# A decoder's recurrent stage: the turns of its four groups in one row, with the work around them placed between the turns

## The chip, the core and the metric

The kernel runs on one core of one Trainium2 chip. The metric is the device time of one execution in microseconds (us), the median of the runs shown. In the text PE is TensorE (matmuls), DVE is VectorE, ACT is ScalarE and POOL is GpSimd.

## What is computed

The reference is a decoder of twelve sublayers on `x` of 16 members x 100 tokens x 128 channels. Each sublayer adds its result to the stream `X`. The change touches only the first, a recurrence with data-dependent decay. Cut to that:

```python
y = layernorm(x)                                    # per token, no gain
xx = shift(y) - y                                   # token before, minus token
m = tanh((y + xx * maa_x) @ maa_w1)                 # 128 columns, four sets of 32
xw, xk, xv, xr = (y + xx * (maa_f + m_f @ maa_w2_f) for f in "wkvr")
r, k, v = xr @ W_r, xk @ W_k, xv @ W_v              # 8 heads of 16
w = exp(-exp(decay + tanh(xw @ decay_w1) @ decay_w2))
def step(S, ins):                                   # S: 16 x 16 per head
    kv = k_t[:, None] * v_t[None, :]
    y_t = r_t @ (S + u[:, None] * kv)
    return w_t[:, None] * S + kv, y_t
x = x + (layernorm(scan(step)) * ln_g + ln_b) @ W_o
```

## The kernel before

The members are worked in 4 groups (`GROUPS`) of 4 (`U`), so a group is 400 token columns (`TOK`), with the 128 channels on the partitions. `rwkv_stage` holds one program for each engine; they meet through semaphores alone, and each engine executes its own list strictly in order. Each program is a hardware loop over the 4 groups (`Fori`), so a group is finished before the next begins, with nothing of two groups side by side. Every tile exists once, except the three that alternate inside the turns.

A group has three parts.

- **Preparation** (L305 to L332). VectorE takes the statistics of `X`, GpSimd raises the variance to the power -1/2 (`norm.power`, L174), VectorE normalises (L180), TensorE turns the rows into columns (L366), VectorE copies them to `x1` (L310) and forms `xx` and `xxx`. Then come the two low-rank products `maa_w1` (L369) and four times `maa_w2` (L372) with a tanh on ScalarE (L419) between them, VectorE's four mixes (L317, L321), and TensorE's projections for decay, receptance `r`, key `k` and value `v` (L376 to L380). ScalarE makes the decay by two exponentials (L423, L425). The bonus term `alpha_v`, which is a token's own key and value, goes over L327, L386 and L331.
- **Sixteen turns** (L335 to L343 on VectorE), one for each value column j of a head. TensorE spreads value column j over the key rows (L393, into PSUM); VectorE multiplies it with the keys (L337, `kv`), and runs the recurrence over all 400 columns in one scan instruction (L342, `state`); GpSimd multiplies by the receptance (L297, `rs`); TensorE sums over the rows of a head into `y_ps` (L399). `kv`, `state` and `rs` have two buffers each, so turn j waits for what turn j-2 left.
- **Completion** (L344 to L357): copy of `y_ps`, turn to rows, addition of the bonus term, statistics, GpSimd's power, normalisation, turn back, gain and bias (L355), output projection `w_o` (L411), addition to `X`.

VectorE's turn, which the change takes apart:

```python
nc.vector.tensor_tensor(kv[b][:, :, 1:T + 1], bank[4 + b]..., kT[:, :, :], ALU.mult)
dve.drain()
if j >= 2:
    dve.wait_ge(rs_ready.sem, rs_ready.at(g, j - 2))
nc.vector.tensor_tensor_scan(state[b]..., decay..., kv[b]..., 0.0, ALU.mult, ALU.add)
```

The first input of L337 lies in PSUM and the second in SBUF. Both inputs of the scan L342 lie in SBUF, and so do both inputs of the state product L297. A `drain` lets the engine's earlier instruction end before the next begins. After this stage a barrier of all engines stands before the next one (`L_self`), which the change does not touch.

## Time and profile before

| | us |
|---|---|
| median of 3 runs | 5155.01 (5140.62 to 5156.73) |
| the profiled execution, its own time | 5163.53 |
| its span, first to last instruction | 5161.7 |
| busy in it: PE / DVE / ACT / POOL | 4133.4 / 2878.9 / 1730.3 / 972.8 |
| the stage that is changed, first memset to last addition | 289.23 |
| mean granted TensorE clock, whole span | 0.847 of full |

The span is the time between the first and the last instruction of the profiled execution. "Busy" is the summed duration of an engine's instructions. Weight loads are counted apart from the matmuls that they overlap. A timeline row gives start, length, engine, line and operation, the tile written and the tiles read, and at its end how long the engine stood idle before and what released it. A length in such a row runs from the start of the instruction to its end, so a hold-up inside the instruction is part of it. A row of a stretch gives its bounds and length, then the busy us and the number of instructions of PE, PE's weight loads, DVE, ACT and POOL, then the granted clock, the share of the DMA engines and GB/s. The granted clock is 1.00 at TensorE's upper level, 2.4 GHz, and 0.50 at its lower one, 1.2 GHz.

### The profile page before, as it was taken

The page shows a single profiled execution, that of the slowest core. Times are in us where ns is not written, and L with a number is a line of the kernel's source. Part 1 is how long each engine was busy: PE and PEld are TensorE (multiplying, and loading weights), DVE is VectorE, ACT ScalarE, POOL GpSimd, SP SyncE. Part 2 cuts the span into 40 slices and gives each one's busy share as a digit, 9 for nine tenths or more (in the row PEclk, how much of TensorE's full clock was granted, in tenths as well). Part 3 has the DMA queues.
Part 4 walks back from the last instruction along what each step waited for, and adds up shares of the span by engine and source line. Part 5 has one row for each costly group of instructions (what it writes and reads, how often), then busy time and mean ns, then how long its engine had stood idle before and what let it go on. Part 6 is the DMA issues. An engine that isn't in the chain of part 4 may idle for free. (4 is left out here: it accounts for less than half of the span.)

```text
span 5161.7 us, 73567 instructions
## 1 busy us (share of the span) xinstructions
PE 4133.4 (80%) x24668; PEld 2151.3 (42%) x24668; DVE 2878.9 (56%) x7056; ACT 1730.3 (34%) x2563; POOL 972.8 (19%) x915
## 2 busy tenths in 40 slices
PE   5668699999986669999978877883568799999962
PEld 2234344444444434444434556441234344444431
DVE  5566565656645546666544444336345566665646
ACT  0034244444442215545532210221144244444420
POOL 1236321221200111111022000000035222222100
PEclk8789699999997759999965786885689699999985
DMA  1000000000000110000000000210000000000000
GB/s 38 0 6 1 21 8 7 9 6 6 6 18 5 12 21 11 11 11 11 5 19 1 3 2 0 55 44 5 12 7 1 23 7 9 6 6 9 3 7 6
DMA packets 112827, 56.37 MB, mean 11 GB/s; under 512 B 102686, under 2 KB 108126, under 8 KB 111582
## 3 DMA queue, kind: packets, MB, share of 16 engines
q1 hardware_dynamic: 112606, 53.59, 4.4%
q8 instruction: 118, 1.93, 0.2%
q14 instruction: 103, 0.84, 0.1%
HBM read 51.06 MB, written 1.98 MB: 10 GB/s over the span
## 5 line engine op out<-in xcount | busy, mean ns | idle before, releaser
L1707 DVE TENSOR_REDUCE L_cross_score_max_parts<-L_cross_scores 128x1 f32<-128x512 f32 (+1 forms) x1344 | 814.9, 652 | 527.3 <-PE L_cross_scores L1853 518.8
L1966 ACT ACTIVATE L_cross_expsT<-L_cross_scoresT 128x800 f32<-128x800 f32 x768 | 608.7, 835 | 739.1 <-PE L_cross_scoresT L1868 738.9
L1868 PE MATMUL L_cross_scoresT<-L_cross_q,L_cross_keys 64*128 64x400 f32 x3072 | 619.8, 513 | 22.2 <-DMA L_cross_q<-L_cross_max_by_tile 22.2
L1877 PE MATMUL L_cross_attended<-L_cross_expsT,L_cross_z 128*64 128x400 f32 x3072 | 605.2, 515 | 0.0
L2223 DVE TENSOR_REDUCE L_cross_score_max_parts<-L_cross_scores 128x1 f32<-128x512 f32 (+1 forms) x672 | 409.9, 652 | 215.9 <-PE L_cross_scores L2325 210.0
L1853 PE MATMUL L_cross_scores<-L_cross_keys_half,L_cross_q_half 64*128 64x512 f16 (+1 forms) x1344 | 341.8, 381 | 44.0 <-DVE L_cross_score_max_parts L1707 36.7
L2458 ACT ACTIVATE L_cross_expsT<-L_cross_scoresT 128x800 f32<-128x800 f32 x352 | 275.6, 834 | 287.9 <-PE L_cross_scoresT L2340 287.9
L1868 PEld LDWEIGHTS L_cross_scoresT<-L_cross_q,L_cross_keys 64*128 64x128 f32 x3072 | 286.4, 190 | 163.6 <-issue 50.2
L1877 PEld LDWEIGHTS L_cross_attended<-L_cross_expsT,L_cross_z 128*64 128x64 f32 x3072 | 187.3, 136 | 227.9 <-issue 186.9
L1853 PEld LDWEIGHTS L_cross_scores<-L_cross_keys_half,L_cross_q_half 64*128 64x128 f16 x1344 | 92.0, 94 | 454.8 <-DVE L_cross_score_max_parts L1707 316.8
L2337 PE MATMUL L_cross_scoresT<-L_cross_q,L_cross_keys 32*128 32x400 f32 x1536 | 190.1, 565 | 32.0 <-DMA L_cross_max_row<-L_cross_max_flat 12.2
L2325 PE MATMUL L_cross_scores<-L_cross_keys_half,L_cross_q_half 64*128 64x512 f16 (+1 forms) x672 | 194.8, 396 | 11.4 <-DVE L_cross_score_max_parts L2223 9.5
L174 POOL TENSOR_TENSOR L_cross_x_norm_rstd<-L_cross_x_norm_var_eps,_cross_x_norm_minus_half 100x1 f32<-100x1 f32 x48 | 26.8, 559 | 935.0 <-DVE L_cross_x_norm_var_eps L147 935.0
L2350 PE MATMUL L_cross_attended<-L_cross_expsT,L_cross_v 128*17 128x200 f32 x2816 | 155.7, 339 | 0.0
L2325 PEld LDWEIGHTS L_cross_scores<-L_cross_keys_half,L_cross_q_half 64*128 64x128 f16 x672 | 51.6, 94 | 195.7 <-DVE L_cross_score_max_parts L2223 148.2
L1665 POOL TENSOR_TENSOR L_cross_q_half<-L_cross_q,const 128x400 f16<-128x400 f32 x64 | 54.6, 854 | 413.3 <-ACT L_cross_q L1957 413.3
L926 POOL TENSOR_TENSOR L_self_probs<-L_self_probs,const 100x800 f32<-100x800 f32 x64 | 122.6, 1916 | 9.4 <-issue 0.4
L924 POOL TENSOR_TENSOR L_self_probs<-L_self_probs,L_self_prob_inv 100x800 f32<-100x800 f32 x64 | 98.9, 1545 | 125.2 <-DVE L_self_prob_inv L967 125.0
L1667 POOL TENSOR_TENSOR L_cross_keys_half<-L_cross_keys,const 128x512 f16<-128x512 f32 x96 | 99.8, 1041 | 115.6 <-ACT L_cross_keys L1959 115.6
L957 DVE TENSOR_REDUCE L_self_score_max<-L_self_scores 100x8 f32<-100x800 f32 x64 | 63.2, 987 | 80.9 <-PE L_self_scores L1066 80.9
L1066 PE MATMUL L_self_scores<-L_self_keys,L_self_xT 128*100 128x400 f32 x256 | 107.3, 545 | 0.0
L3832 PE MATMUL L_bits_bank<-const,L_bits_h 100*128 100x100 f32 x128 | 25.5, 380 | 100.2 <-DVE L_bits_h L3738 100.2
(637 smaller groups left out, 7103.0 us busy)
## 6 DMA issues: line engine op xcount, KB each, us to landing
L_cross_ctx<-ctx_rows SPq DMA_DIRECT2D x48, 352.0 KB
L_cross_ctxT<-ctx_cols SPq DMA_DIRECT2D x32, 361.0 KB, 4.1
weights<-L_self_weights_in SPq DMA_DIRECT2D x2, 1218.0 KB, 6.8
weights<-L_experts_weights_in SPq DMA_DIRECT2D x1, 2306.5 KB, 8.7
weights<-L_cross_weights_in SPq DMA_DIRECT2D x2, 1153.0 KB, 5.4
weights<-L_experts_weights_in SPq DMA_DIRECT2D x1, 2199.0 KB, 8.7
weights<-L_rwkv_weights_in SPq DMA_DIRECT2D x1, 1700.5 KB, 14.1
weights<-L_mlp_weights_in SPq DMA_DIRECT2D x2, 643.5 KB, 3.7
```

Source lines behind the costliest of these rows:

```text
L926: nc.gpsimd.tensor_tensor(p[b][:, :, :], p[b][:, :, :], mask, ALU.mult).then_inc(probs_ready.sem, 1)
L1066: last = nc.tensor.matmul(s_ps[N % 2][0:T, b, 0:4 * T], xT[g % 2][:, 0, tokens(n // 2)], keys[g % 2][:, h:h + 4, tokens(n // 2)], start=Tr ...
L1707: nc.vector.tensor_reduce(top3[:, at, k:k + 1], s_ps[s][:, 0:width], AX.X, ALU.max).then_inc(s_read.sem, 1)
L1853: nc.tensor.matmul(s_ps[s][:, 0:width], q16[i][on, tile_cut(tile)], keys16[i][on, PIECES[k]], start=True, stop=True).then_inc(s_made.sem, 1)
L1868: last = nc.tensor.matmul(t_ps[n % 2][:, s, 0:GROUP], keys[i][on, c * 128:(c + 1) * 128], q[i][on, f * GROUP:(f + 1) * GROUP], start=True, ...
L1877: last = nc.tensor.matmul(o_ps[64 * s:64 * s + 64, 0:GROUP], z[i][:, c, 0, :], p[n % 4][:, s, :], start=(c == 0), stop=(c == STEPS_UNIT - 1))
L1966: nc.scalar.activation(p[n % 4][:, :, :], t_ps[n % 2][:, :, 0:GROUP], ACT.Exp, scale=scale).then_inc(exp_done.sem, 1)
L2223: nc.vector.tensor_reduce(top3[:, at, k:k + 1], s_ps[s][:, 0:width], AX.X, ALU.max).then_inc(s_read.sem, 1)
L2325: nc.tensor.matmul(s_ps[s][:, 0:width], q16[i % 2][on, cut], keys16[i % 2][on, CUTS[k]], start=True, stop=True).then_inc(s_made.sem, 1)
L2337: nc.tensor.matmul(t_ps[:, r, 0:BLOCK], keys[i % 3][lane(r), n * 128:(n + 1) * 128], q[i % 3][lane(r), :, :].rearrange("p a t -> p (a t)") ...
L2350: last = nc.tensor.matmul(o_ps[32 * r:32 * r + PAIR_ROWS, two], v[i % 3][:, n, 2 * r + t, :], exps(i, n)[:, r, two], start=(n == 0 and t = ...
L2458: last = nc.scalar.activation(dst[0:m, 2 * half:2 * half + 2, :], t_ps[0:m, 2 * half:2 * half + 2, 0:BLOCK], ACT.Exp, scale=scale)
```

## The change

The four hardware loops are replaced by one written-out row of 64 turns (`SLOTS`), turn J being value column j = J mod 16 of group g = J div 16. On each engine the row has 16 further steps at its end, without turns, for the completion of the last group. Between the turns of group g stand the preparation of group g+1 (`after`), the completion of group g-1 (`before`) and the statistics of group g+2 (`after2`), each step at a fixed j. Group 0 is prepared ahead of the row.

- The key product goes to GpSimd. It cannot read the spread values where they are, in PSUM, so ScalarE first copies them to SBUF (`v_spread`, a new tile in two buffers). In each turn GpSimd executes the key product of turn J and then the state product of turn J-1. VectorE keeps the scan.
- The normalisation and three kinds of copies go from VectorE to ScalarE. For that GpSimd makes two more small products of 4 elements after each power (`scales`, the negative mean times the scale).
- The four low-rank products use two PSUM banks in two halves, not four banks at once: the second half (`second_lora(g, 1)`) waits until the first half is mixed.
- `decay`, `rT`, `kT`, `alpha_v` and the mixed input of the values have two buffers, and there is a second set of norm tiles. TensorE's sum over the heads runs 3 turns behind (`LATER`), before 2.

```diff
+    SLOTS, LATER = GROUPS * HS6, 3
     with Stage(core, name, GROUPS) as st:
...
+        def around(J):
+
+            g, j = divmod(J, HS6)
+            return j, g, 1 <= g <= GROUPS, g + 1 < GROUPS, g + 2 < GROUPS
...
         @block.gpsimd
         def _(pool):
+            nc.gpsimd.memset(minus_one[:, :], -1.0)
             norm.constants(pool)
-            with pool.Fori(0, GROUPS) as g:
-                norm.power(pool, g, 0)
-                for j in range(HS6):
-                    pool.wait_ge(state_ready.sem, state_ready.at(g, j))
-                    if j >= 2:
-                        pool.wait_ge(y_made.sem, y_made.at(g, j - 2))
-                    nc.gpsimd.tensor_tensor(rs[j % 2][:, :, :], rT[:, :, :], state[j % 2][:, :, 0:T], ALU.mult).then_inc(rs_ready.sem, 1)
-                norm.power(pool, g, 1)
+            norm_y.constants(pool)
+
+            def scales(of, i, g, applied):
+
+                if g >= 1:
+                    pool.wait_ge(applied.sem, applied.at(g - 1))
+                pool.wait_ge(of.var_ready.sem, of.var_ready.at(g))
+                nc.gpsimd.tensor_tensor(of.rstd[:, :], of.var[:, :], of.half[:, :], ALU.pow)
+                nc.gpsimd.tensor_tensor(minus_mean[i][:, :], of.mv[:, :, 0], minus_one[:, :], ALU.mult)
+                pool.drain()
+                nc.gpsimd.tensor_tensor(offset[i][:, :], minus_mean[i][:, :], of.rstd[:, :], ALU.mult).then_inc(of.rstd_ready.sem, 1)
+
+            def times_receptance(J):
+                pool.wait_ge(state_ready.sem, state_ready.at(0, J))
+                if J >= 2:
+                    pool.wait_ge(y_made.sem, y_made.at(0, J - 2))
+                nc.gpsimd.tensor_tensor(rs[J % 2][:, :, :], rT[J // HS6 % 2][:, :, :], state[J % 2][:, :, 0:T], ALU.mult).then_inc(rs_ready.sem, 1)
+
+            for g in range(2):
+                scales(norm, 0, g, xn_ready)
+            for J in range(SLOTS + HS6):
+                j, g, before, after, after2 = around(J)
+                if J < SLOTS:
+                    if j == 0:
+                        pool.wait_ge(rk_ready.sem, rk_ready.at(g))
+                    pool.wait_ge(v_copied.sem, v_copied.at(0, J))
+                    if J >= 2:
+                        pool.wait_ge(state_ready.sem, state_ready.at(0, J - 2))
+                    nc.gpsimd.tensor_tensor(kv[J % 2][:, :, 1:T + 1], vs[J % 2][:, :, :], kT[g % 2][:, :, :], ALU.mult).then_inc(kv_ready.sem, 1)
+                if 1 <= J <= SLOTS:
+                    times_receptance(J - 1)
+                if before and j == 6:
+                    scales(norm_y, 1, g - 1, yn_ready)
+                if after2 and j == 15:
+                    scales(norm, 0, g + 2, xn_ready)
...
+            def mix(g, f):
+                dst = xv[g % 2][:, :, :] if f == 2 else mixed[:, f, :, :]
+                dve.wait_ge(lora_made.sem, lora_made.at(g, f // 2))
+                nc.vector.scalar_tensor_tensor(dst, by_member(bank[2 + f % 2][:, 0:TOK]), w("maa")[:, f:f + 1], xx[:, :, :], ALU.add, ALU.mult)
                 dve.drain()
-                for f in range(4):
-                    last = nc.vector.tensor_tensor(mixed[:, f, :, :], mixed[:, f, :, :], x1[:, :, 1:T + 1], ALU.add)
-                last.then_inc(mixed_ready.sem, 1)
-                dve.wait_ge(proj_made.sem, proj_made.at(g))
-                nc.vector.tensor_copy(rT[:, :, :], bank[6][:, 0:TOK].rearrange("p (u t) -> p u t", u=U))
-                nc.vector.tensor_copy(kT[:, :, :], bank[7][:, 0:TOK].rearrange("p (u t) -> p u t", u=U))
+                last = nc.vector.tensor_tensor(dst, dst, x1[:, :, 1:T + 1], ALU.add)
+                if f % 2 == 1:
+                    last.then_inc(mixed_ready.sem, 1)
...
-                for j in range(HS6):
-                    b = j % 2
-                    dve.wait_ge(v_made.sem, v_made.at(g, j))
-                    nc.vector.tensor_tensor(kv[b][:, :, 1:T + 1], bank[4 + b][:, 0:TOK].rearrange("p (u t) -> p u t", u=U),
-                                            kT[:, :, :], ALU.mult).then_inc(kv_ready.sem, 1)
-                    dve.drain()
...
+            statistics(0)
+            shift(0)
+            statistics(1)
+            for f in range(4):
+                mix(0, f)
+            bonus(0)
+            for J in range(SLOTS + HS6):
+                j, g, before, after, after2 = around(J)
+                if J < SLOTS:
+                    if j == 0:
+                        dve.wait_ge(decay_ready.sem, decay_ready.at(g))
+                    dve.wait_ge(kv_ready.sem, kv_ready.at(0, J))
+                    if J >= 2:
+                        dve.wait_ge(rs_ready.sem, rs_ready.at(0, J - 2))
+                    nc.vector.tensor_tensor_scan(flat(state[J % 2][:, :, :]), flat(decay[g % 2][:, :, :]), flat(kv[J % 2][:, :, :]),
+                                                 0.0, ALU.mult, ALU.add).then_inc(state_ready.sem, 1)
+                    if j == 0:
+                        own_values(g)
+                if after:
+                    if j == 2:
+                        shift(g + 1)
+                    elif j in (5, 6, 8, 9):
+                        mix(g + 1, (5, 6, 8, 9).index(j))
+                    elif j == 12:
+                        bonus(g + 1)
+                if before:
+                    if j == 3:
+                        add_past(g - 1)
+                    elif j == 4:
+                        statistics_y(g - 1)
+                    elif j == 10:
+                        add_output(g - 1)
+                if after2 and j == 13:
+                    statistics(g + 2)
...
+            for J in range(SLOTS + HS6):
+                j, g, before, after, after2 = around(J)
+                if J < SLOTS:
+                    if J >= 2:
+                        pe.wait_ge(v_copied.sem, v_copied.at(0, J - 2))
+                    nc.tensor.matmul(v_ps[J % 2][:, 0:TOK], w("wv_spread")[:, j * C:(j + 1) * C], flat(xv[g % 2][:, :, :]), start=True, stop=True).then_inc(v_made.sem, 1)
+                c = J - LATER
+                if 0 <= c < SLOTS:
+                    pe.wait_ge(rs_ready.sem, rs_ready.at(0, c))
...
+                if before:
+                    if j == 4:
+                        turn_y(g - 1)
+                    elif j == 8:
+                        turn_yn(g - 1)
+                    elif j == 10:
+                        project_out(g - 1)
+                if after:
+                    if j == 1:
+                        turn_x(g + 1)
+                    elif j == 5:
+                        first_lora(g + 1)
+                    elif j == 6:
+                        second_lora(g + 1, 0)
+                    elif j == 9:
+                        second_lora(g + 1, 1)
+                    elif j == 12:
+                        project(g + 1)
+                    elif j == 13:
+                        decay_lora(g + 1)
+                    elif j == 15:
+                        own_weights(g + 1)
...
+            for J in range(SLOTS + HS6):
+                j, g, before, after, after2 = around(J)
+                if J < SLOTS:
+                    act.wait_ge(v_made.sem, v_made.at(0, J))
+                    if J >= 2:
+                        act.wait_ge(kv_ready.sem, kv_ready.at(0, J - 2))
+                    nc.scalar.copy(vs[J % 2][:, :, :], by_member(v_ps[J % 2][:, 0:TOK])).then_inc(v_copied.sem, 1)
+                if before:
+                    if j == 3:
+                        copy_y(g - 1)
+                    elif j == 7:
+                        normalise_y(g - 1)
+                    elif j == 9:
+                        copy_yn(g - 1)
+                if after:
+                    if j == 1:
+                        copy_x(g + 1)
+                    elif j == 5:
+                        first_tanh(g + 1)
+                    elif j == 12:
+                        take_projections(g + 1)
+                    elif j == 13:
+                        decays(g + 1)
+                if after2 and j == 15:
+                    normalise_x(g + 2)
```


Three places of the built program, as its rows stand. In them a name ends in its buffer's number where numbers are shown, and `waits` names the semaphores. **GpSimd, before:** the start of a group's loop, its power and the first two state products.

```order
L174 TENSOR_TENSOR L0_rwkv_norm_rstd<-L0_rwkv_norm_var_eps,L0_rwkv_norm_minus_half 100x4 [waits norm_var_ready]
L294 ISA
L297 TENSOR_TENSOR L0_rwkv_rs0<-L0_rwkv_rT,L0_rwkv_state0 128x400 [waits state_ready]
L294 REGISTER_ALU
L297 TENSOR_TENSOR L0_rwkv_rs1<-L0_rwkv_rT,L0_rwkv_state1 128x400 [waits state_ready]
```

**GpSimd, now:** the passage from group 0 to group 1, turns 14 to 17.

```order
L341 TENSOR_TENSOR L0_rwkv_kv0<-L0_rwkv_v_spread0,L0_rwkv_kT0 128x4x100 [waits state_ready,v_copied]
L329 TENSOR_TENSOR L0_rwkv_rs1<-L0_rwkv_rT0,L0_rwkv_state1 128x400 [waits y_made,state_ready]
L341 TENSOR_TENSOR L0_rwkv_kv1<-L0_rwkv_v_spread1,L0_rwkv_kT0 128x4x100 [waits state_ready,v_copied]
L329 TENSOR_TENSOR L0_rwkv_rs0<-L0_rwkv_rT0,L0_rwkv_state0 128x400 [waits y_made,state_ready]
L320 TENSOR_TENSOR L0_rwkv_norm_rstd<-L0_rwkv_norm_var_eps,L0_rwkv_norm_minus_half 100x4 [waits norm_var_ready,xn_ready]
L321 TENSOR_TENSOR L0_rwkv_minus_mean0<-L0_rwkv_norm_mean_var,L0_rwkv_minus_one 100x4
L323 TENSOR_TENSOR L0_rwkv_minus_mean_rstd0<-L0_rwkv_minus_mean0,L0_rwkv_norm_rstd 100x4
L341 TENSOR_TENSOR L0_rwkv_kv0<-L0_rwkv_v_spread0,L0_rwkv_kT1 128x4x100 [waits state_ready,v_copied,rk_ready]
L329 TENSOR_TENSOR L0_rwkv_rs1<-L0_rwkv_rT0,L0_rwkv_state1 128x400 [waits y_made,state_ready]
L341 TENSOR_TENSOR L0_rwkv_kv1<-L0_rwkv_v_spread1,L0_rwkv_kT1 128x4x100 [waits state_ready,v_copied]
```

Each state product now has a key product ahead of it, and the three small operations for group 2 stand between the last turn of group 0 and the first key product of group 1; the last state product of group 0 stands behind that key product.

**ScalarE, before:** the whole list of a group's loop.

```order
L419 ACTIVATE L_rwkv_mT<-L_rwkv_bank 128x400 [waits m_made]
L421 ACTIVATE L_rwkv_dT<-L_rwkv_bank 64x400 [waits proj_made]
L423 ACTIVATE L_rwkv_exp_ww<-L_rwkv_bank,weights 128x400 [waits ww_made]
L425 ACTIVATE L_rwkv_decay<-L_rwkv_exp_ww 128x4x100
L417 REGISTER_ALU
```

**ScalarE, now:** from turn 12 to turn 15 of group 0, up to what stands ahead of the copy for turn 16; `v_spread` is the copy that the key product reads, `xn` the normalised group 2.

```order
L580 ACTIVATE L_rwkv_dT<-L_rwkv_bank 64x400 [waits proj_made]
L581 COPY L_rwkv_rT<-L_rwkv_bank 128x400
L582 COPY L_rwkv_kT<-L_rwkv_bank 128x400
L610 COPY L_rwkv_v_spread<-L_rwkv_bank 128x400 [waits kv_ready,v_made]
L586 ACTIVATE L_rwkv_exp_ww<-L_rwkv_bank,weights 128x400 [waits ww_made]
L588 ACTIVATE L_rwkv_decay<-L_rwkv_exp_ww 128x4x100
L610 COPY L_rwkv_v_spread<-L_rwkv_bank 128x400 [waits kv_ready,v_made] x2
L559 ACTIVATE L_rwkv_xn<-X,L_rwkv_minus_mean_rstd,L_rwkv_norm_rstd 100x128 [waits norm_rstd_ready,xT_made]
L559 ACTIVATE L_rwkv_xn<-X,L_rwkv_minus_mean_rstd,L_rwkv_norm_rstd 100x128 x3
```

Four kinds of work are new on the engine, and the copies of the spread values stand in one queue with all of them. The four instructions of `xn` wait for GpSimd's three small operations and stand ahead of the copy for turn 16.

**TensorE, before:** the projections and what follows in a group's loop, up to the bonus product.

```order
L376 MATMUL L_rwkv_bank<-L_rwkv_mixed,weights 64x400 [waits mixed_ready]
L377 MATMUL L_rwkv_bank<-L_rwkv_mixed,weights 128x400
L378 MATMUL L_rwkv_bank<-L_rwkv_mixed,weights 128x400
L380 MATMUL L_rwkv_bank<-weights,L_rwkv_mixed 100x128 x4
L383 MATMUL L_rwkv_bank<-L_rwkv_dT,weights 128x400 [waits d_ready]
L386 MATMUL L_rwkv_bank<-const,L_rwkv_ruk 100x8 [waits ruk_ready]
```

**TensorE, now:** turns 12 and 13 of group 0 (L517 spreads a value column, L525 sums over the heads, L469 to L473 are the projections for group 1).

```order
L517 MATMUL L_rwkv_bank<-L_rwkv_mixed_v,weights 128x400 [waits v_copied]
L525 MATMUL L_rwkv_bank<-L_rwkv_rs,const 128x400 [waits rs_ready]
L469 MATMUL L_rwkv_bank<-L_rwkv_mixed,weights 64x400 [waits mixed_ready]
L470 MATMUL L_rwkv_bank<-L_rwkv_mixed,weights 128x400
L471 MATMUL L_rwkv_bank<-L_rwkv_mixed,weights 128x400
L473 MATMUL L_rwkv_bank<-weights,L_rwkv_mixed_v 100x128 x4
L517 MATMUL L_rwkv_bank<-L_rwkv_mixed_v,weights 128x400 [waits v_copied]
L525 MATMUL L_rwkv_bank<-L_rwkv_rs,const 128x400 [waits rs_ready]
L478 MATMUL L_rwkv_bank<-L_rwkv_dT,weights 128x400 [waits d_ready]
```

The projections stand between two turns. The spread value for turn 13 stands behind them.

## Rows read from the trace of the kernel before

**Rows 1.** Stretches: turns, preparation, completion, whole stage. Columns: section on the profile.
```profile
44.20:74.40 30.20, 24.90 (x60) 10.13 (x59) 28.69 (x32) 0.00 (x0) 14.48 (x15) 0.97 0.00 1
...
87.00:115.50 28.50, 16.70 (x41) 8.46 (x42) 11.13 (x30) 3.42 (x5) 1.01 (x1) 0.62 0.00 0
...
288.80:301.40 12.60, 4.60 (x19) 3.00 (x18) 5.37 (x20) 0.00 (x0) 1.97 (x2) 0.75 0.00 1
12.17:301.40 289.23, 185.84 (x472) 86.31 (x472) 180.86 (x328) 13.66 (x20) 69.92 (x73) 0.81 0.02 7
```

**Rows 2.** Timeline, group 0, one turn: start us, us, engine, line, operation.
```profile
47.76 0.83 PE L393 MATMUL L_rwkv_bank<-L_rwkv_mixed,weights 128*128 128x400 f32 x2
47.86 0.96 POOL L297 TENSOR_TENSOR L_rwkv_rs<-L_rwkv_rT,L_rwkv_state 128x400 f32<-128x400 f32 x1 [0.93 <-DVE L_rwkv_state L342]
48.34 1.34 DVE L342 TENSOR_TENSOR_SCAN L_rwkv_state<-L_rwkv_decay,L_rwkv_kv 128x404 f32<-128x404 f32 x1
48.88 0.94 PE L399 MATMUL L_rwkv_bank<-L_rwkv_rs,const 128*128 128x400 f32 x2 [0.29 <-POOL L_rwkv_rs L297]
49.60 0.54 DVE L337 TENSOR_TENSOR L_rwkv_kv<-L_rwkv_bank,L_rwkv_kT 128x400 f32<-128x400 f32 x1
49.76 0.96 POOL L297 TENSOR_TENSOR L_rwkv_rs<-L_rwkv_rT,L_rwkv_state 128x400 f32<-128x400 f32 x1 [0.94 <-DVE L_rwkv_state L342]
```

**Rows 3.** Timeline, group 0, the first scan and the first state product.
```profile
44.88 1.00 DVE L342 TENSOR_TENSOR_SCAN L_rwkv_state<-L_rwkv_decay,L_rwkv_kv 128x404 f32<-128x404 f32 x1
45.96 0.96 POOL L297 TENSOR_TENSOR L_rwkv_rs<-L_rwkv_rT,L_rwkv_state 128x400 f32<-128x400 f32 x1 [27.29 <-DVE L_rwkv_state L342]
```

**Rows 4.** Timeline, group 0, preparation of a group.
```profile
18.71 1.12 DVE L180 TENSOR_SCALAR L_rwkv_xn<-X,L_rwkv_norm_mean_var,L_rwkv_norm_rstd 100x128 f32 x4 [1.12 <-POOL L_rwkv_norm_rstd L174]
...
22.16 0.64 DVE L314 SCALAR_TENSOR_TENSOR L_rwkv_xxx<-L_rwkv_xx,weights,L_rwkv_x_shifted 128x400 f32<-128x400 f32 x1
...
29.90 2.26 DVE L317 SCALAR_TENSOR_TENSOR L_rwkv_mixed<-L_rwkv_bank,weights,L_rwkv_xx 128x400 f32<-128x400 f32 x4 [7.11 <-PE L_rwkv_bank L372]
32.23 2.03 DVE L321 TENSOR_TENSOR L_rwkv_mixed<-L_rwkv_mixed,L_rwkv_x_shifted 128x400 f32<-128x400 f32 x4
34.31 1.59 PE L376 MATMUL L_rwkv_bank<-L_rwkv_mixed,weights 128*64 128x400 f32 x2 [4.46 <-DVE L_rwkv_mixed L321]
...
39.90 0.57 DVE L324 COPY L_rwkv_rT<-L_rwkv_bank 128x400 f32<-128x400 f32 x1 [5.64 <-PE L_rwkv_bank L380]
...
42.50 3.89 PE L393 MATMUL L_rwkv_bank<-L_rwkv_mixed,weights 128*128 128x400 f32 x6
```

**Rows 5.** Timeline, last group, from the last state product to the last addition.
```profile
288.81 0.96 POOL L297 TENSOR_TENSOR L_rwkv_rs<-L_rwkv_rT,L_rwkv_state 128x400 f32<-128x400 f32 x1 [0.93 <-DVE L_rwkv_state L342]
...
300.71 0.69 DVE L357 TENSOR_TENSOR X<-X,L_rwkv_bank 100x512 f32 x1 [2.12 <-PE L_rwkv_bank L411]
```

**Rows 6.** Timeline of the next stage: the same normalisation split over GpSimd and ScalarE.
```profile
303.36 1.01 POOL L911 TENSOR_TENSOR L_self_norm_rstd<-L_self_norm_var_eps,L_self_norm_minus_half 100x4 f32<-100x4 f32 x1 [1.55 <-DVE L_self_norm_var_eps L147]
303.92 2.05 ACT L1140 COPY L_self_wk_wq<-L_self_scores 128x512 f32<-128x512 f32 x4 [46.60 <-PE L_self_scores L1013]
...
304.68 0.20 POOL L914 TENSOR_TENSOR L_self_minus_mean_rstd<-L_self_minus_mean,L_self_norm_rstd 100x4 f32<-100x4 f32 x1
305.83 1.66 ACT L1121 ACTIVATE Z<-X,L_self_minus_mean_rstd,L_self_norm_rstd 100x128 f32<-100x128 f32 x4
...
315.42 0.68 DVE L942 TENSOR_TENSOR Z<-Y,weights 100x512 f32<-100x512 f32 x1
315.59 1.38 POOL L911 TENSOR_TENSOR L_self_norm_rstd<-L_self_norm_var_eps,L_self_norm_minus_half 100x4 f32<-100x4 f32 x1 [4.90 <-DVE L_self_norm_var_eps L147]
```

**Rows 7.** GpSimd's groups by line: a 128x400 product, contiguous.
```profile
L3109 POOL TENSOR_TENSOR L_gqa_keys_apart<-L_gqa_kT,const 128x400 f32<-128x400 f32 x16 | 13.5, 854 | 11.3 <-DVE L_gqa_kT L3151 11.3
```

**Rows 8.** Stretches of 4 us at the end of group 0's turns.
```profile
72.00:76.00 4.00, 2.08 (x6) 0.59 (x4) 2.27 (x3) 0.00 (x0) 1.93 (x2) 1.00 0.00 0
76.00:80.00 4.00, 1.05 (x6) 0.40 (x4) 2.68 (x13) 0.00 (x0) 0.00 (x0) 0.99 0.00 0
```

212 lines of the change are left out of this document (131 added, 81 removed).

## Prediction

> **What bounds the kernel now.** I began with the stretches. The recurrent stage takes 289.23 us of the span, and in it VectorE is busy for 180.86 and TensorE for 185.84 [rows 1]. A group falls into three parts, of which the rows show one each: turns of 30.20 us, in which VectorE works for 28.69; a preparation of 28.50 us, in which it works for 11.13; and a completion of 12.60 us, in which it works for 5.37. So outside the turns, some 41 us of a group's 71, the engines wait for one another one after the other, and that is time which neighbouring groups could fill.
>
> Then the timeline of a turn [rows 2]. State products start at 47.86 and 49.76: a turn is 1.90 us. The rows say what makes it up. The scan starts at 48.34, while GpSimd's product runs to 48.82, and takes 1.34 us. The first scan of a group, beside which GpSimd stands still, takes 1.00 [rows 3]. From 48.82 to the scan's end at 49.68 is 0.86, about one undisturbed scan. The scan has waited inside its row for GpSimd. The key product beside it, with one input in PSUM, takes 0.54 although GpSimd's product starts within it. The reverse is in the next stage [rows 6]: a power of 1.01 us on GpSimd takes 1.38 when a VectorE product with two SBUF inputs (315.42 to 316.10) is under way at its start, and ends 0.87 after that product. So **a GpSimd product and a VectorE instruction with two SBUF inputs exclude each other**, and a turn is one state product plus one scan: 0.96 + 0.86 + the handovers of 0.08.
>
> **The change, part by part.** Times are from the profiled execution, 5163.53 us, of which the span is 5161.7; it lies 8.5 us above the median of 5155.01, so I sum differences and take them off either.
>
> (a) *Start to the first key product.* Before, the stage starts at 12.17, and its first key product stands at about 44.2, its own 0.54 and a drain ahead of the first scan at 44.88 [rows 3]. Added on this path: two small products and a drain after the power, 304.88 - 304.37 = 0.5; normalisation on ScalarE, 1.66 against 1.12, 0.5 [rows 4, 6]; one more handover each way as the low-rank products go in two halves, 0.3 (the four products and the mixes, 2.26 and 2.03, were in sequence already: VectorE's idle 7.11 ahead of the first mix ends with them [rows 4]); and the copy of the spread values, 2.05 / 4 = 0.5, with its handover. Together 2.0: 34.0 us to the first key product.
>
> (b) *64 turns.* The key product moves to the engine that the scan excludes. Each turn is then two GpSimd products and one scan, none beside another. Upper end: the old turn plus a product, 1.90 + 0.97 = 2.87. Lower end: the scan after a release, 0.86, one product in full, 0.96, and one that has waited for the scan and so starts 0.14 ahead (0.87 for 1.01, above), 0.83: 2.65. A contiguous product of this size takes 0.854 [rows 7], which would take another 0.1 off; the key product writes into rows of 101, so I take the rows' 0.96. The lower end holds if the scan, which is waiting when GpSimd ends one product, goes ahead of GpSimd's next. I take 2.70, near it, as the scan waits longest in every turn: 172.8 us. What VectorE is relieved of, 0.54 a turn, gives nothing back.
>
> On arbitration the Trainium skill ("SBUF — State Buffer", section "Who interferes with whom") says that the order of issue decides who blocks, which speaks for 2.65: the sum below would be 3 us less. Against the move altogether speaks "GPSIMD Engine Reference" (section "Performance versus the Vector engine"), with about 2.6 cycles an element for a two-input product against 1 on VectorE; at its 1.2 GHz that is an estimated 0.87 us for 400 columns. The trace has 0.96, and the sum with 0.87 would be 12 us lower, two products in each of 64 turns.
>
> (c) *GpSimd's small operations within the row:* three for the completed groups 0 to 2, two for the statistics of groups 2 and 3, each 303.36 to 304.88 = 1.5 us [rows 6]. A scan may run beside part of them. Between 0.6 and 1.5 each, 1.2 taken: 6 us.
>
> (d) *VectorE's other instructions with two SBUF inputs* for groups 1 to 3: the difference, `xxx` (0.64), four second halves of the mixes (2.03 for four), the bonus (0.64) [rows 4]: 3.9 us a group with the difference at some 0.6, 11.7 in all, each of which holds GpSimd off. All else of VectorE (mixes from PSUM, statistics, additions) lies beside GpSimd's products, which leave it about 1.9 us in each turn; the longest such step, statistics, is the 1.55 that GpSimd idles ahead of the power in rows 6. Its cost is nothing while GpSimd bounds the turn.
>
> (e) *ScalarE's queue at two passages between groups.* The four instructions of the normalised group (1.66) can only follow GpSimd's power, and the copy of the spread values for the next turn is queued behind them (0.5). The next key product waits for the copy, and the last state product stands behind that: 1.66 + 0.5 + 0.15 = 2.3 us in which GpSimd has nothing. Groups 2 and 3 alone have it: 4.6 us.
>
> (f) *TensorE's queue in front of the spread values.* The projections take from 34.31 to 39.9, 5.5 us, mostly at the lower clock level [rows 4]. Ahead of them in the queue is a sum over the heads, 0.9, and behind them the spread for turn 13; on ScalarE a tanh and two copies, 1.5, stand before that turn's copy, 0.5. With handovers 8.6 us after the state product that starts it, where two turns, 5.4, are available: 3.2 late. At the upper level a spread takes 0.83 against 3.89 / 3 = 1.30 [rows 2, 4], so the projections about 3.5, and the delay is 1.2. The low-rank halves add between 0 and 1.6. Per group 0.5 to 5, 2.5 taken: 7.5 us for three groups.
>
> (g) *End.* The last state product, 1.0, then the completion, which before took 301.40 - 289.77 = 11.6 [rows 5] and gains the 1.0 of (a): 13.6.
>
> Sum: 34.0 + 172.8 + 6 + 11.7 + 4.6 + 7.5 + 13.6 = **250 us against 289, 39 us less.** Everything after the stage's barrier stays. With all lower ends (2.65; 3; 1.5) it is 238, 51 less; with all upper ends (2.87; 7.5; 15) it is 270, 19 less. From the median: **5116 us**, between 5104 and 5136; from the profiled execution, 5124.5.
>
> **The rivals.**
>
> *TensorE becomes the bound, at its lower level.* In the preparation of group 1 its mean clock is 0.62 of full [rows 1]; here too it may not be dense enough. Then a spread and a sum are 1.30 each, 2.6 of the turn, and between the turns stand per group 16.7 us of preparation and 4.6 of completion [rows 1]. 64 x 2.6 + 3 x 21.3 = 230 us in place of the 203 of (b) to (f): 11 less than before, about **5144**. Against it: in the turn of 2.7 us TensorE would have 1.77 at the upper level, 0.66 of the time; the stretch 72 to 76, with 2.08 of 4 busy, still has a clock of 1.00, and the low clock of the next preparation comes only behind a stretch with 1.05 of 4 [rows 8, 1]. The delays at the passages are of that kind, so single dips are likely, the whole row is not. Chance 0.08.
>
> *The exclusion does not bind* (the 1.34 has another cause). A turn is then GpSimd's two products, 1.93, and (d) costs nothing: 49 + 12 us less again, of which TensorE's delays, with less cover, take back some 10. About **5065**. Against it stand both directions of the same reading. Chance 0.04.
>
> *Every change of owner costs both sides their start again*, where I let the waiting side start within its row. A product then counts as 1.33 (0.96 and the 0.37 by which the power grew) and a scan as its row's 1.34: a turn of 4.0, 64 x 1.3 = 83 us more than (b), **5199, slower than before**. This decides from a turn of 2.70 + 39 / 64 = 3.3 us upward. For it: the scan's row does say 1.34 [rows 2]. Against it: 0.86 after the release is less than an undisturbed 1.00, so the start is not paid twice. Chance 0.05, with a part for a queue that I have read too kindly.
>
> *The groups do not overlap as written*, since one late step holds all engines in order. If each of the three inner groups loses another 8 us at its mixes and projections, the gain is 15: **5140**. VectorE's list has no step that waits for the other group's last turn; chance 0.07.
>
> **How the numbers follow.** The forecast has 0.76. A measurement of this kernel can tell 0.3% from no change, 15.5 us, so "faster" is below 5139.5. The forecast and the second rival are faster, and half of the fourth; nearly all of the first rival and the other half are within; the third is slower, with 0.01 of the first. Faster 0.84, within 0.10, slower 0.06. The range holds 8 in 10 with the bounds above and the scatter of the runs (5140.62 to 5156.73): 5094 to 5141.
>
> **What would show it.** In the changed profile: scans and state products at a mean distance of 2.6 to 2.9 us (3.3 or more: third rival; 1.9: second); GpSimd's rows longer than 0.96 where it waited for a scan; GpSimd idle for some 2.3 us at the two passages, released by `v_spread`; gaps at turn 13 of groups 0 to 2; the granted clock of the row near 1.00 with dips (0.5 throughout: first rival); a stage of 238 to 270 us. It would be wrong in its main step if the stage were shorter than 230 with turns under 2.4.

## The result and the profile after

The changed kernel takes **5074.12 us** (median of 4, 5070.53 to 5078.31) beside 5152.16 of the kernel before (4 runs, 5140.62 to 5156.73): ratio **0.9856, 95% interval [0.9841, 0.9871]**. That is 78 us less, where 39 were forecast, and below the range of 5094 to 5141. The profiled execution took 5072.28 us, its span is 5070.5.

Below are three stretches of it, with the columns as in [rows 1]: the whole stage to the next stage's start, the row of turns from the first key product to the end of the last state product, and the end.

```profile
12.19:254.79 242.60, 163.80 (x472) 81.56 (x472) 153.34 (x213) 62.18 (x133) 177.47 (x155) 0.89 0.02 9
48.12:240.34 192.22, 140.89 (x413) 69.67 (x412) 140.80 (x165) 50.90 (x110) 173.10 (x143) 0.91 0.00 1
240.34:254.79 14.45, 5.75 (x18) 3.48 (x18) 3.10 (x14) 2.82 (x6) 1.38 (x3) 0.50 0.00 1
```

GpSimd's instructions cover 173.10 us of the row's 192.22. A part of that is waiting inside its rows, as the next lines show: a plain turn of 2.60 us has 0.96 of one product and 0.82 of another that are GpSimd's own work. So it is the chain of GpSimd's two products and VectorE's scan that bounds the turn, as the prediction had it. The timeline of a plain turn in group 3:

```profile
228.02 1.72 POOL L341 TENSOR_TENSOR L_rwkv_kv<-L_rwkv_v_spread,L_rwkv_kT 128x400 f32<-128x400 f32 x1
...
229.70 0.96 POOL L329 TENSOR_TENSOR L_rwkv_rs<-L_rwkv_rT,L_rwkv_state 128x400 f32<-128x400 f32 x1
229.78 1.74 DVE L416 TENSOR_TENSOR_SCAN L_rwkv_state<-L_rwkv_decay,L_rwkv_kv 128x404 f32<-128x404 f32 x1 [0.86 <-POOL L_rwkv_kv L341]
...
230.62 1.72 POOL L341 TENSOR_TENSOR L_rwkv_kv<-L_rwkv_v_spread,L_rwkv_kT 128x400 f32<-128x400 f32 x1
```

Read it against [rows 2]. The scan waits inside its row for the state product, which ends at 230.66, and ends 0.86 later, at 231.52. The key product waits inside its row for the scan and ends 0.82 after it, at 232.34. A turn is 0.96 + 0.86 + 0.82 less overlaps, 2.60 us, against 1.90 before.

The start, ahead of group 0's first key product:

```profile
18.86 0.20 POOL L323 TENSOR_TENSOR L_rwkv_minus_mean_rstd<-L_rwkv_minus_mean,L_rwkv_norm_rstd 100x4 f32<-100x4 f32 x1
19.14 1.28 ACT L559 ACT_TABLE_LOAD   x1 [19.14 <-POOL L_rwkv_minus_mean_rstd L323]
20.44 1.65 ACT L559 ACTIVATE L_rwkv_xn<-X,L_rwkv_minus_mean_rstd,L_rwkv_norm_rstd 100x128 f32<-100x128 f32 x4
```

And the first passage between groups, first GpSimd's rows, then ScalarE's. GpSimd's next key product needs the copy of the spread values, and that copy stands behind ScalarE's normalisation:

```profile
90.24 0.96 POOL L329 TENSOR_TENSOR L_rwkv_rs<-L_rwkv_rT,L_rwkv_state 128x400 f32<-128x400 f32 x1
91.16 1.70 POOL L320 TENSOR_TENSOR L_rwkv_norm_rstd<-L_rwkv_norm_var_eps,L_rwkv_norm_minus_half 100x4 f32<-100x4 f32 x1
...
95.92 1.03 POOL L341 TENSOR_TENSOR L_rwkv_kv<-L_rwkv_v_spread,L_rwkv_kT 128x400 f32<-128x400 f32 x1 [2.56 <-issue]
96.91 0.96 POOL L329 TENSOR_TENSOR L_rwkv_rs<-L_rwkv_rT,L_rwkv_state 128x400 f32<-128x400 f32 x1
...
93.77 1.65 ACT L559 ACTIVATE L_rwkv_xn<-X,L_rwkv_minus_mean_rstd,L_rwkv_norm_rstd 100x128 f32<-100x128 f32 x4 [6.96 <-POOL L_rwkv_minus_mean_rstd L323]
95.33 0.85 ACT L610 COPY L_rwkv_v_spread<-L_rwkv_bank 128x400 f32<-128x400 f32 x2
```

The profile puts GpSimd's 2.56 us down to "issue" and not to the copy. That the copy was what it waited for is read from the times: the first of the two copies begins at 95.33 and takes just under 0.5 us, and the key product begins at 95.92.

Now the part that the prediction left out. From the start of one stage's loads to the next's, the two profiled executions differ by:

| stretch | before | after | difference |
|---|---|---|---|
| recurrent stage | 289.5 | 242.6 | -46.9 |
| first cross attention stage | 912.8 | 886.6 | -26.2 |
| all other stages | 3947.3 | 3929.1 | -18.2 |

So the profiled executions differ by 44 us outside of the stage, but the one of before lies 11 us above its median. In the medians of the runs, with the stage and 14.0 us (12.2 ahead of it, 1.8 around the span) taken off, what stands outside is 4848.7 before and 4817.5 after: 31 us less, in code that the change does not touch. So the excess over the forecast is 8 us in the stage and 31 outside.

The first cross attention stage (`L0_cross`) works two members in each pass of a hardware loop, in seven passes. The stretches of one pass, member by member, first of before, then of after:

```profile
740.02:797.79 57.77, 54.32 (x315) 25.07 (x311) 32.85 (x81) 25.55 (x36) 12.10 (x10) 1.00 0.04 8
797.79:850.86 53.07, 50.91 (x285) 23.73 (x287) 32.54 (x80) 20.55 (x29) 12.06 (x11) 0.97 0.03 7
```

```profile
746.46:799.17 52.71, 51.40 (x299) 24.01 (x297) 32.68 (x80) 22.59 (x33) 12.00 (x11) 1.00 0.03 7
799.17:852.55 53.38, 52.06 (x303) 24.30 (x301) 32.78 (x80) 23.26 (x33) 12.09 (x10) 1.00 0.03 7
```

The same work, some 600 matmuls, takes 110.84 us before and 106.09 after. Six passes follow on a jump back of the loop. In before they take 110.82 us on average (109.2 to 112.4), which is 4.7 more than 106.1. The timeline of before, where VectorE's list goes from one pass to the next:

```profile
792.20 0.29 DVE L142 BATCH_NORM_STATS2 L_cross_x_norm_stats<-Y 100x6 f32 x1 [3.05 <-issue]
...
794.40 0.15 DVE L147 TENSOR_SCALAR L_cross_x_norm_var_eps<-L_cross_x_norm_mean_var 100x1 f32<-100x1 f32 x1 [1.65 <-issue]
...
797.68 2.48 DVE L1707 TENSOR_REDUCE L_cross_score_max_parts<-L_cross_scores 128x1 f32<-128x512 f32 x4
...
798.42 0.39 PE L1853 MATMUL L_cross_scores<-L_cross_keys_half,L_cross_q_half 64*128 64x512 f16 x1 [2.73 <-DVE L_cross_score_max_parts L1707]
```

and its stretches of 2 us behind that:

```profile
798.00:800.00 2.00, 1.36 (x6) 0.53 (x8) 2.00 (x4) 0.00 (x0) 2.00 (x1) 1.00 0.00 0
800.00:802.00 2.00, 2.00 (x10) 0.61 (x8) 1.09 (x3) 0.00 (x0) 1.62 (x3) 0.54 0.00 0
802.00:804.00 2.00, 2.00 (x10) 0.98 (x8) 1.29 (x2) 0.47 (x1) 2.00 (x2) 0.61 0.00 0
```

VectorE stands idle for 3.05 and 1.65 us with nothing to wait for ("issue"), its maxima come late, TensorE waits 2.73 us for them, and then its clock is granted at 0.54 and 0.61 for some 4 us. In the changed kernel the same row reads:

```profile
848.54 0.29 DVE L142 BATCH_NORM_STATS2 L_cross_x_norm_stats<-Y 100x6 f32 x1 [0.24 <-issue]
```

Here TensorE waits at most 0.2 us for the maxima, and the clock stays at 1.00. In what follows, "the gap" is this idle time of VectorE behind the jump. The expectations of the first eight experiments were written before I saw it, and take the outside time for a matter of the clock and of when the stages start.

### The profile page after: what moved, and what is told of

The parts are those of the page before. It is cut to its first block and busy times, and to the rows that moved or that the text cites. A ratio compares the mean times of both kernels' runs of the same rounds, so it can differ in the third digit from the quotient of the medians.

```text
span 5070.5 us, 73544 instructions
## 1 busy us (share of the span) xinstructions
PE 4081.5 (80%) x24668; PEld 2129.9 (42%) x24668; DVE 2850.2 (56%) x6941; ACT 1777.1 (35%) x2676; POOL 1078.9 (21%) x997
## 5 line engine op out<-in xcount | busy, mean ns | idle before, releaser
L2528 PE MATMUL L_cross_scores<-L_cross_keys_half,L_cross_q_half 64*128 64x512 f16 (+1 forms) x672 | 194.8, 393 | 11.5 <-DVE L_cross_score_max_parts L2426 9.5
L416 DVE TENSOR_TENSOR_SCAN L_rwkv_state<-L_rwkv_decay,L_rwkv_kv 128x404 f32<-128x404 f32 x64 | 103.5, 1618 | 45.0 <-POOL L_rwkv_kv L341 44.9
L341 POOL TENSOR_TENSOR L_rwkv_kv<-L_rwkv_v_spread,L_rwkv_kT 128x400 f32<-128x400 f32 x64 | 100.6, 1572 | 34.4 <-ACT L_rwkv_v_spread L610 29.1
```

The lines of the kernel that those rows point to most:

```text
L416: nc.vector.tensor_tensor_scan(flat(state[J % 2][:, :, :]), flat(decay[g % 2][:, :, :]), flat(kv[J % 2][:, :, :]), 0.0, ALU.mult, ALU.add) ...
L2528: nc.tensor.matmul(s_ps[s][:, 0:width], q16[i % 2][on, cut], keys16[i % 2][on, CUTS[k]], start=True, stop=True).then_inc(s_made.sem, 1)
```

## The experiments

All times are medians, with the kernel before beside them on the same chip (5144.68 to 5145.93, 17 to 19 runs each time). The runs of one kernel spread over 8 to 27 us. "Outside" is the median less the profile's stage and 14.0. The pauses of experiments 3, 4, 7 and 8 are made so:

```python
pause = st.sb("pause", [128, 2048])                    # "pause of n", ahead of the first statistics
for _ in range(n):
    nc.vector.memset(pause[:, :], 0.0); dve.drain()    # 2.30 us from one to the next
```

### 1. Key product on VectorE in the row

```diff
-                    nc.gpsimd.tensor_tensor(kv[J % 2][:, :, 1:T + 1], vs[J % 2][:, :, :], kT[g % 2][:, :, :], ALU.mult).then_inc(kv_ready.sem, 1)
...
-                    dve.wait_ge(kv_ready.sem, kv_ready.at(0, J))
+                    dve.wait_ge(v_made.sem, v_made.at(0, J))
+                    nc.vector.tensor_tensor(kv[J % 2][:, :, 1:T + 1], by_member(v_ps[J % 2][:, 0:TOK]), kT[g % 2][:, :, :], ALU.mult).then_inc(kv_ready.sem, 1)
+                    dve.drain()
```

(ScalarE's copies and their waits go; TensorE's sum moves to two turns behind the spread.)

> The row of 64 turns as in the change, but the key product stays on VectorE and reads PSUM, with no copy of the spread values; the sum over the heads runs 2 turns behind. Exclusion theory (a GpSimd product and a VectorE instruction with two SBUF inputs exclude each other, and nothing else sets the turn): plain turns go back from 2.60 to 1.90 us, but VectorE is then full, so the preparation and completion between the turns (about 13 us of VectorE a group) lie on the path: stage of about 205 to 220 us against the 242.6 of the change, some 30 less. Rival (the move of the key product is what lets the groups overlap, VectorE being the bound otherwise): stage of 240 us or more. For the time outside the stage: if it depends on when the later stages start, it may be anything between the 4828 of the change's profile and the 4872 of the one before; if it belongs to the change's program, it stays at 4828.

Measured: 5083.96 us, ratio 0.9887 [0.9862, 0.9912]; stage 233.6, between the two theories (205 to 220, and 240 or more); outside 4836.4. Plain turns fell to 1.90 as expected, but a group still has distances of 4.4 to 8.3 us between state products:

```profile
70.49 0.63 DVE L363 SCALAR_TENSOR_TENSOR L_rwkv_mixed_v<-L_rwkv_bank,weights,L_rwkv_xx 128x400 f32<-128x400 f32 x1 [1.52 <-PE L_rwkv_bank L458]
...
73.43 0.96 POOL L328 TENSOR_TENSOR L_rwkv_rs<-L_rwkv_rT,L_rwkv_state 128x400 f32<-128x400 f32 x1 [3.42 <-DVE L_rwkv_state L412]
```

VectorE's list meets a mix before TensorE has its operand, and the next key product and scan stand behind it. The longest distances are of the same kind: 5.47 us of waiting for such an operand, and 4.95 for ScalarE's copy of the keys ahead of the bonus. The table of slots was made for turns of 2.60. The stage is 9 us shorter than the change's, and the whole kernel is 10 us longer: the first sign that something outside moves on its own.

### 2. Key product on GpSimd in the old loop

```diff
-                    nc.vector.tensor_tensor(kv[b][:, :, 1:T + 1], bank[4 + b][:, 0:TOK].rearrange("p (u t) -> p u t", u=U),
-                                            kT[:, :, :], ALU.mult).then_inc(kv_ready.sem, 1)
+                        nc.gpsimd.tensor_tensor(kv[i % 2][:, :, 1:T + 1], vs[i % 2][:, :, :], kT[:, :, :], ALU.mult).then_inc(kv_ready.sem, 1)
```

(ScalarE's copy of the spread values comes in, and GpSimd's product of turn i stands ahead of the state product of turn i-1, as in the change.)

> The kernel before, with its loop over the groups, and only the key product moved to GpSimd, with ScalarE's copy of the spread values. Exclusion theory: a turn goes from 1.90 to 2.60, as in the change, 64 x 0.70 = 45 us, and each group's first product waits about 1 us more: the stage takes 335 to 342 us against 289.5. Rival (GpSimd's own rate and not the exclusion sets the turn): two products of 0.96 are 1.92 a turn, the stage stays at 290 to 295.

Measured: 5215.46 us, ratio 1.0143 [1.0122, 1.0164]; stage 340.6, which is 51 more than before, at turns of 2.60:

```profile
62.29 1.72 POOL L299 TENSOR_TENSOR L_rwkv_kv<-L_rwkv_v_spread,L_rwkv_kT 128x400 f32<-128x400 f32 x1
...
63.97 0.96 POOL L305 TENSOR_TENSOR L_rwkv_rs<-L_rwkv_rT,L_rwkv_state 128x400 f32<-128x400 f32 x1
64.04 1.74 DVE L347 TENSOR_TENSOR_SCAN L_rwkv_state<-L_rwkv_decay,L_rwkv_kv 128x404 f32<-128x404 f32 x1 [0.86 <-POOL L_rwkv_kv L299]
```

So the move of the key product is a loss in the old loop; the gain of the change comes from the row, in which the groups overlap.

### 3 and 4. Pauses: 22 writes in the change, 5 in the kernel before

> The change, with 22 memsets on a scratch tile ahead of VectorE's first statistics, a pause that should be some 47 us (45 to 50), so that every later stage starts about when it did before the change. Start-time theory (what the stages behind the changed one take depends on when they start, through the granted clock): the first cross stage goes back from 886.6 toward 912.8 and the time outside the stage from 4828 toward 4872, total 5140 to 5165. Program theory (it belongs to the code as built): outside stays at 4828, total 5074 + 47 = 5121. Chance theory (each execution falls differently): the profile can show either, and the timed runs scatter by 20 us or more.

> The kernel before with 5 such memsets, a pause of about 10 us. Start-time theory: the total moves by something other than 10 us, as the first cross stage meets the clock differently: 5125 to 5175, not 5165 by rule. Program and chance theory: total 5152 + 10 = 5162.

Measured: the change with 49.5 us of pause takes 5140.68, ratio 0.9996 [0.9985, 1.0007], outside 4834.6. The kernel before with 12 us of pause takes 5129.23, ratio 0.9975 [0.9961, 0.9989], **less than without it**: outside 4813.7. The first total lies in the range of the start-time theory (5140 to 5165), but not for its reason: the first cross stage took 883.9 and did not go back toward 912.8, while the last one (`L3_cross`, the same code further on) took 905.4 for the change's 891.6. The single runs spread over 27 and 22 us, so these two alone do not rule out chance. A longer stage that makes the kernel shorter speaks against a time that belongs to the old and the new stage as such; it does not show what it belongs to.

### 5. Experiment 1 with its steps retimed

```diff
-                    elif j in (5, 6, 8, 9):
+                    if j in (6, 7, 10, 10):
...
-                if after2 and j == 13:
+                if after2 and j == 11:
```

(VectorE's mixes and statistics; GpSimd's `scales` and ScalarE's `normalise_x` of a group go from 15 to 11, `take_projections` from 12 to 10. Also: bonus 13, `add_output` 9, `scales` of y 4, `turn_x` and `copy_x` 0, `first_lora` and its tanh 4, `turn_y` 3, `turn_yn` 7, `project_out` 9, `decays` 14, `normalise_y` 5, `copy_yn` 8.)

> The row with the key product on VectorE, as in the first experiment (stage 233.6 us, outside of it 4839), with the steps moved between the slots: VectorE's mixes to slots 6, 7, 10, 10, its statistics to 11 and its bonus to 13, GpSimd's two norms to 4 and 11, ScalarE's and TensorE's steps to match. If the 7 to 8 us distances of the first experiment were steps that VectorE's list met before their operands were ready, and nothing of the engines' capacity, the stage loses most of them: a group is then near 16 x 1.90 plus the steps' own work, 40 to 43 us, and the stage 205 to 218 us. The rival, that VectorE's own work fills the groups, leaves it at 228 to 236. The rest of the kernel is 4815 to 4860 as in the runs so far, so the whole is 5035 to 5090 us by the first and 5058 to 5110 by the second.

Measured: 5051.12 us, ratio 0.9809 [0.9794, 0.9824]; stage **201.1**, 4 us under the lower end of the first theory (205 to 218) and far from its rival (228 to 236). Groups are 38.5, 40.9, 40.0 and 31.2 us. VectorE's rows, with the scans' waiting in them, cover 39.78 of 42 us now, and TensorE's clock holds:

```profile
48.00:90.00 42.00, 35.24 (x109) 16.77 (x107) 39.78 (x60) 5.41 (x12) 18.63 (x21) 1.00 0.00 1
90.00:132.00 42.00, 35.26 (x120) 17.70 (x120) 39.26 (x70) 7.75 (x17) 19.93 (x23) 1.00 0.00 1
```

With suitable slots the stage is 41.5 us shorter with the key product where it was than the change makes it. The change with every slot moved was not run. Its start, 64 turns at 2.60 and its end are 217 us by themselves, so even with nothing between the turns it would stay above 201.1.

### 6. The change with its normalisation steps earlier

```diff
-                if after2 and j == 13:
+                if after2 and j == 11:
...
-                if after2 and j == 15:
+                if after2 and j == 12:
...
-                if after2 and j == 15:
+                if after2 and j == 14:
```

(VectorE's statistics, GpSimd's `scales`, ScalarE's `normalise_x`.)

> The change with three numbers of its table altered: VectorE's statistics of group g+2 in slot 11 for 13, GpSimd's scales in slot 12 for 15, ScalarE's normalisation in slot 14 for 15, so that ScalarE's copy of the next values no longer stands behind a wait for the scales. The changed kernel has distances of 6.4 to 6.7 us at two passages where a plain turn has 2.60. If these 4 us each are that queue and no more, the stage falls from 242.6 to 234 to 238 us. The rival, that they are the sum of GpSimd's own small instructions, which are only moved, leaves 241 to 244. Outside of the stage 4810 to 4860 us.

Measured: 5063.8 us, ratio 0.9845 [0.983, 0.986]; stage 233.5, 9.1 less than the change and just under the 234 to 238 expected; outside 4816.3. The distances at both passages are 2.60 (6.67 and 6.36 in the change); of the 7.8 us that they held above a plain turn, 2.1 came back at slot 11 (4.15 in groups 0 and 1, where the change has 2.73 and 3.43), which is what GpSimd's own small instructions cost. The other 3.4 us of the stage lie elsewhere: 1.5 of them ahead of the first state product, which stands at 49.51 for 51.05.

### 7 and 8. Pauses again: 5 writes in the change, 11 in the kernel before

> The change with five writes of a 128x2048 tile (11 to 12 us together) ahead of its stage's first statistics: stage 252 to 256 us. If what stands outside of the stage depends on when it starts, it takes another value than the 4817 us of the change, anywhere in the 4810 to 4860 of the runs so far; if it were a property of the changed kernel (less left over from the stage for what follows), it stays at 4817 within 5 us and the whole is 5083 to 5090 us.

> The kernel before with eleven writes of a 128x2048 tile (25 us together) at the same place: stage 313 to 316 us. By the theory of starting times what stands outside is anywhere in 4810 to 4860 us, not necessarily the 4842 of the kernel before nor the 4814 of its 12 us pause. By a fixed value of the old stage's program it is 4842 within 5 us, and the whole 5169 to 5175 us.

Measured: 5069.5 us, ratio 0.9861 [0.9844, 0.9879], stage 252.5, outside 4803.0; and 5142.18, ratio 0.9993 [0.9982, 1.0004], stage 314.8, outside 4813.4. The kernel before with 25 us of pure waiting is as fast as without. Both theories of a fixed value fall (4817 and 4842, within 5). "Depends on the start" is not refuted, but it foretells nothing, and experiments 1 and 6, with equal stages (233.6 and 233.5), differ by 20 us outside. Laying the cross stages of ten traces beside each other then gave two classes, by the one row shown above, and a second theory: what matters is **how many VectorE instructions lie ahead of the loop** in the program.

### 9. Ten instructions more on VectorE in the kernel before, without a pause

```diff
+            for _ in range(5):
+                nc.vector.memset(pad[:, 0:1], 0.0)
+                dve.drain()
```

> The kernel before with ten more instructions on VectorE in its recurrent stage, five writes of one column with a drain behind each: the count of the fourth experiment (the 12 us pause of the kernel before) without its time. In the first cross attention stage the traces so far fall in two classes. In before, the first, second and fifth experiments VectorE starts its statistics behind the loop's jump after 2.7 to 3.05 us of idle time that is put down to issue, TensorE waits up to 2.7 us for the maxima, and the stage takes 896 to 913 us; in the change and the others this gap is 0.23 to 0.28 us and the stage takes 884 to 887. Theory of place: the gap depends on where the loop's 284 VectorE instructions lie in the program, that is on how many instructions stand ahead of it (836, 818 and 1088 with the gap; 846, 858, 1019, 1029 and 1063 without, which fits a boundary every 256 instructions that the loop must not cross twice). Then these ten alone take the gap away: cross stage 884 to 887, all outside of the recurrent stage 4808 to 4820, stage 290 to 291, the whole 5112 to 5124 us. Theory of starting time: nothing starts later by more than 1 us, so the gap stays, the cross stage takes 908 to 914 and the whole 5138 to 5152.

Measured: **5117.10 us**, ratio 0.9946 [0.993, 0.9962]; stage 290.0, cross stage 884.0, outside 4813.1. The row of the loop's next pass:

```profile
998.99 0.30 DVE L142 BATCH_NORM_STATS2 L_cross_x_norm_stats<-Y 100x6 f32 x1 [0.24 <-issue]
```

### 10. 66 instructions more on VectorE in the change

```diff
+            for i in range(66):
+                nc.vector.memset(pad[:, i:i + 1], 0.0)
```

> The changed kernel with 66 one-column writes ahead of its first statistics on VectorE, which puts 1085 instructions ahead of the cross stage's loop, 61 past a multiple of 256, between the 50 and the 68 at which the gap was seen. By the theory of place the gap of 2.7 to 3.1 us comes back and the cross stage takes 900 to 913 instead of 886.6 us; the recurrent stage is 244 to 250 us for the writes, and the whole 5088 to 5112 us. If place means nothing the whole is 5076 to 5084.

Measured: **5115.90 us**, ratio 0.9946 [0.9931, 0.996]; stage 243.4, cross stage 907.8, outside 4858.5. The gap is back:

```profile
967.49 0.30 DVE L142 BATCH_NORM_STATS2 L_cross_x_norm_stats<-Y 100x6 f32 x1 [2.94 <-issue]
```

The whole is 4 us above the upper end. The last cross stage (`L3_cross`), which the expectation did not count in, got the gap too (918.5 us for 891.6). For the two stages together, 41 us are lost outside.

### 11. Experiment 5 with 16 instructions more

(They are one-column writes at the same place as in experiment 10.)

> The fifth experiment (key product on VectorE in the row, steps retimed; stage 201.1 us, 4836 outside, 5051.12 the whole) with 16 one-column writes ahead of its first statistics on VectorE: 1104 instructions ahead of the cross stage's loop for 1088, 80 past a multiple of 256 for 64. By the theory of place the gap goes, the cross stage falls from 903.9 to 884 to 887 us, the stage is 201 to 203 and the whole 5023 to 5037 us. By the theory of starting time nothing moves but by 1 us: 5048 to 5056.

Measured: **5026.35 us** (5 runs, 5019.0 to 5036.78), ratio **0.9765 [0.9751, 0.9778]**; stage 203.6, cross stage 884.2, outside 4808.8. The stage is 0.6 us above its range, all else is inside. This is the best version: 119 us under the kernel before beside it, and 48 under the change's median, which is from another session.

### 12. A pause on GpSimd in the kernel before, VectorE's program unchanged

```diff
+            for _ in range(5):
+                nc.gpsimd.memset(pad[:, :], 0.0)
+                pool.drain()
             norm.constants(pool)
```

> The kernel before with a pause of five writes of a 128x2048 tile on GpSimd ahead of its constants, so that the recurrent stage and all that follows start their work some 10 to 20 us later and VectorE's program stays as it was. By the theory of place the gap of about 3 us in the cross stage's loop stays, its time is 905 to 914 us, the time outside of the recurrent stage 4836 to 4848, and the whole is longer than before by what the stage is longer. By the theory of starting time the cross stage falls to 884 to 887 us as it did with the 12 and 25 us pauses on VectorE, and the whole is 5115 to 5140 us.

Measured: 5154.56 us, ratio 1.0014 [1.0002, 1.0027]; the stage is only 6.1 us longer (295.6; the writes took 9.49, partly beside the statistics), the cross stage 912.6, outside 4845.0. The start moved by 6 us, where 10 to 20 were meant, the gap stayed (2.76 at 909.85), and the median rose by 9. The stronger half of the control is experiment 9, where the stage's end moved by 0.5 us and the gap went. Nor is it the scratch tile, whose place in memory could matter: experiments 10 and 11 have the same one, and the gap in the first alone.

### What the twelve say together of the outside time

The count is of VectorE's instructions in the built program, drains and branches too, ahead of the loop of 284 in the first and in the last cross stage (`L0_cross`, `L3_cross`).

| run | count, first / last | gap, first / last | cross stages | outside |
|---|---|---|---|---|
| before | 836 / 4082 | yes / no | 912.8 / 885.2 | 4841 to 4849 |
| 12 | 836 / 4082 | yes / no | 912.6 / 885.1 | 4845.0 |
| 1 | 1088 / 4333 | yes / no | 908.5 / 895.1 | 4836.4 |
| 5 | 1088 / 4333 | yes / no | 903.9 / 885.1 | 4836.0 |
| 3 | 1063 / 4308 | no / yes | 883.9 / 905.4 | 4834.6 |
| 2 | 818 / 4064 | yes / yes | 895.7 / 904.7 | 4860.9 |
| 10 | 1085 / 4330 | yes / yes | 907.8 / 918.5 | 4858.5 |
| after | 1019 / 4264 | no / no | 886.6 / 891.6 | 4817.5 |
| 6 | 1019 / 4264 | no / no | 886.6 / 883.6 | 4816.3 |
| 7 | 1029 / 4274 | no / no | 884.1 / 884.3 | 4803.0 |
| 4, 9 | 846 / 4092 | no / no | 884.0, 884.0 / 890.4, 884.9 | 4813.7, 4813.1 |
| 8 | 858 / 4104 | no / no | 884.1 / 885.0 | 4813.4 |
| 11 | 1104 / 4349 | no / no | 884.2 / 888.2 | 4808.8 |

None: 4803 to 4818; one: 4835 to 4849; two: 4859 to 4861. The three classes do not overlap in the medians. In single executions the outside time does overlap (experiment 3's profiled one has 4815.1 with one gap), since other stages scatter too. The cross stages themselves do not: the first takes 883.9 to 886.6 without the gap and 895.7 to 912.8 with it, the last 883.6 to 895.1 and 904.7 to 918.5. The DMA queues of the cross stage, from its first member's normalisation (queue, kind: packets, MB, share), before:

```profile
q14 instruction: 36, 0.29, 0.1%
q8 instruction: 8, 0.13, 0.1%
```

and after:

```profile
q8 instruction: 9, 0.15, 0.1%
q14 instruction: 5, 0.04, 0.0%
```

With the gap, instructions are fetched again, in packets of 8 KB: the pass shown above (740 to 852) has 6 of these in before, and the pass of after has none. Over the whole span queue q14 has 103 packets before, 79 after, 73 in experiment 9, 140 in experiment 10. The Trainium skill ("Runtime: NRT & Kernel Launch", section "Instruction fetch mechanics") says that most engines hold only two blocks of 256 instructions and that a taken branch to a target outside of them waits for a DMA fetch. The runs agree in kind. With a period of 256, the first loop has the gap at remainders 50, 61, 64 and 68 of its count and none at 39 and 78 or further off; the last one has it at 212, 224 and 234 and none at 178 and 237 or further off. By the Trainium skill's two blocks of 256 a loop of 284 would reach into a third block from 27 of 256 starting places, an estimate that both windows allow. A period of 128 would fit the same runs. The two loops have the gap at different remainders, so the count is not the address. So block size and edge stay open.

## Why the prediction was wrong, and where it was right

**The step that failed** is "Everything after the stage's barrier stays". The prediction put that term at nothing and gave no reason. Outside, 31 us went, and that alone takes 5116 to 5085, below the range. The change put 183 VectorE instructions more ahead of the first cross stage's loop (1019 for 836), and with that the gap went from it, which had cost 4.7 us in each of six passes; the stage took 886.6 for 912.8. These 26 us are most of the 31; the rest is of the size by which other stages scatter. Experiments 9, 10 and 12 show that the cause is the place in the program and not the time of the start. What is fetched there, and over what boundary, is not shown. It is no merit of the row: ten idle instructions do the same to the kernel before (experiment 9), and 66 undo it in the change (experiment 10). The 8 us by which the stage itself came out shorter would have left the whole at 5108, inside the range. Without gaps on either side the change is worth 43 us: 5117.10 (experiment 9) against 5074.12, medians from two sessions in which the kernel before differed by 7; by the profiled stages alone it is 46.9. That would be near the forecast of 39.

**The stage** (to the last addition at 254.53: 242.3 against the sum's 250), term by term:

| term | forecast | measured | how it is made up |
|---|---|---|---|
| (a) start | 34.0 | 35.9 | the table load, 1.28, now behind the scales; this I missed |
| (b) 64 turns | 172.8 | 166.7 | 2.60, not 2.70: 63 of these and a first of 2.9 |
| (c), (e) scales and passages | 10.6 | 13.7 | passages 4.07 and 3.76 above a plain turn (3.5 each forecast), scales of y 2.06, 2.36 and 1.47 |
| (d), (f) VectorE's pairs, TensorE's delays | 19.2 | 11.5 | the difference with `xxx` 0.95 a group, a mix 0.34, low-rank half behind TensorE 2.33 and 1.85 |
| last turn | | -0.7 | no key product behind it |
| (g) end | 13.6 | 15.1 | clock 0.50 in the whole of it |

*The exclusion and its price* were right. Each side waits in its row for the other. I took 2.70 where the lower end was 2.65; it is 2.60, as rows also overlap by some 0.04. Who waits first goes first: in the turn above the scan's row begins at 229.78 and the second key product's at 230.62, and the scan ends first. The trace agrees with the rule of the order of issue that the prediction cites from the Trainium skill ("SBUF — State Buffer", section "Who interferes with whom"). Experiment 2 shows the price of the key product's move without the row: 0.70 us in each of 64 turns, 45 of the 51 us.

*(d) was too dear.* A mix's second half, a VectorE instruction with two SBUF inputs, makes its turn 2.94 for 2.60: it costs 0.34 and not its own 0.5. The difference and `xxx` together cost 0.95 and not some 1.2. *(e) was right* in place and near in size (GpSimd idle for 2.56 and 2.25 us, 2.3 forecast), though the profile names "issue" and not `v_spread`. Experiment 6 shows that most of it can be had back by changing three slots. *(f)*: the gap at turn 13 was foretold and is small (0.83 at most); the larger ones are at the second low-rank half, in groups 1 and 2, which I had given 0 to 1.6.

*The rivals.* TensorE as the bound fell: the row's mean clock is 0.91, and GpSimd's rows cover 90% of it. "The exclusion does not bind" and "every change of owner costs both starts" fell with 2.60 between their 1.93 and 4.0. "The groups do not overlap as written" fell for the change (passages of 6.4 and 6.7, no more), but something of its kind befell experiment 1. What decided the number was on no list: that the change moves code.

*"Wrong if the stage were shorter than 230 with turns under 2.4"* did not come about; the whole left the range though the stage, at 242, did not leave its own (238 to 270).

## What to carry to other kernels

Look for pairs of engines that exclude each other before you move work from one to the other. Here the scan and GpSimd's products did, so the key product, moved to GpSimd, made every turn 0.70 us longer and gave nothing back. The overlap of groups won 47 us in spite of it; with the key product left on VectorE it won 56 with the same slots, and 88 with the slots set to the shorter turn. When untouched stages change their time, compare the same row of both traces for idle time put down to "issue" at a hardware loop's jump, and count the instructions ahead of that loop. A few idle instructions are the control for an edit in front of a loop: here they took 28 us, half a per cent, off the kernel before. So before reading a difference of that size as the edit's own, run the kernel before with a few of them.

## What was not expected of the hardware

- A hardware loop of 284 VectorE instructions lost 2.7 to 3.5 us at its jump, in some programs another 1.0 to 2.4 us a few instructions later, or neither (0.23 to 0.28), by its place in the program. In the pass shown above this cost 4.7 us: 3.0 of TensorE's idle time, and 1.8 in its rows, of lower clock. In experiment 12 three of the six passes had the gap with the clock at 1.00 throughout and lost 3.1; in experiment 2 a pass lost 2.1. Fourteen programs, with ten different counts in each of the two stages, sort by the count without exception.
- The loss can be larger than TensorE's wait: 2.73 us of it, with the clock at 1.00, were followed by some 4 us at 0.54 to 0.61.
- A power on a 100x4 tile with a scan ahead takes 1.70 us for 1.01, GpSimd waiting in its row as for a large product.
- GpSimd writes 128x2048 float32 in 1.90 us (9.49 for five, with drains between), VectorE in 1.76, with 0.53 of idle time between two writes that have a drain between them.
- What stays open: within a class the outside time still differs by up to 15 us (4803 to 4818). In single profiles the stage `ttt_stage` differs most: 211.4 us at a granted clock of 0.68 before, 203.1 at 0.72 after, 193.3 at 0.77 in experiment 7. Why is open; no run was made on it.
